# A new explicit step order for the change from layer 1 to layer 2 of a four-layer graph network

## The chip, the cores and the metric

The kernel runs on one core of a Trainium2 chip: TensorE (PE), VectorE (DVE), ScalarE (ACT), GpSimd (POOL) and SyncE (SP), each with its own in-order queue of instructions. The metric is the device time of one execution in microseconds.

## The reference

Sixteen graphs of 512 nodes with 256 features and an adjacency matrix of labels go through four layers, one after the other. Layer 0 is a transformer encoder (two layer norms, attention with 8 heads, an MLP with GELU); layer 1 is attention with 8 heads and one layer norm behind it, without an MLP; layer 2 is attention with one head; layer 3 is a gated label-wise aggregation. The change touches only the passage from layer 0 to layer 1 (the first and the second layer). Cut to what is computed there, with `x` the graph's rows:

```python
# layer 0
nx = _ln(x, ln1_g, ln1_b)
q, k, v = heads(nx @ wq + bq), heads(nx @ wk + bk), heads(nx @ wv + bv)
bias = jnp.where(adj > 0, 0.1 * edge * adj, -jnp.inf)[:, None]
attn = jax.nn.softmax(q @ k.T / np.sqrt(HD) + bias, axis=-1)
x1 = x + (merge(attn @ v) @ wo + bo)
n2 = _ln(x1, ln2_g, ln2_b)
x = x1 + jax.nn.gelu(n2 @ w1 + b1, approximate=False) @ w2 + b2
# layer 1: no norm ahead, no MLP
q, k, v = heads(x @ Wq + bq), heads(x @ Wk + bk), heads(x @ Wv + bv)
attn = jax.nn.softmax(masked(q @ k.T * scale), axis=-1)
x = _ln(x + merge(attn @ v) @ Wo + bo) * gamma + beta
```

## The kernel before

`encoder_phase` runs layers 0 and 1 as one stream of 32 passes: pass g below 16 is graph g in layer 0, pass g from 16 on is graph g - 16 in layer 1. These texts call a pass a graph and number it 0 to 31. Two graphs' buffers exist (`g % 2`), so that neighbours overlap.

A graph's work has three parts. **Prep**: x is loaded (loadx), a residual copy is made on GpSimd (res), x is normalised in layer 0, turned on TensorE (turna.0, .1) and split in a high and a low half on ScalarE and VectorE (fhia, floa); then the products qk.0 to .3 and v.0, .1, whose results ScalarE and VectorE split again (qhi, qlo, val). **Heads**: 32 items, 8 heads by 4 tiles of 128 queries. Item i is a score matmul (L804) from `stack` tiles that SyncE fills (stack0.h, stack1.h, L745), a row step on VectorE that adds the mask and takes the maximum (L1015), an exponential on ScalarE (L900), four turns on TensorE (L811), a copy of the turned tile by ScalarE or VectorE (L906, L1023), and per four items a mix with the values (L824). **Tail**: the inverse sums (inv, wide, spread, scale), project, x1; in layer 0 then the second norm (stats2, rstd2, norm2, turnb, fhib, flob), up.0 to .7, eight GELUs on ScalarE (L951), their split (hi on GpSimd, L786; lo on VectorE, L1070), down.0 to .3 with sum.0 to .3 (L1078), and the store.

The order of the steps on each engine is written out explicitly. `ORDERS_0` and `ORDERS_1` are the repeating pattern of a layer; `ORDERS_0_TO_1` lists the passage step by step with the graph behind an @ (`gelu.0@15`). `work(engine)` yields layer 0's pattern without the steps that the list names, then the list, then layer 1's pattern without them. In layer 0's pattern a graph's eight GELUs follow each other with only copies between them.

An engine takes its steps strictly in this order and waits on semaphores for what a step needs. The waits that matter here: a score waits for its stack tile and for the row step three items back; a row step waits for the turn four items back; a turn waits for its exponential and for the copy two items back; the results of all UNITS (up, down, turna, qk, v and so on) go to two PSUM banks in turn (`claim`), so a unit waits until the unit two back is read: up.2 waits for gelu.0, turna.0@17 behind up.7@15 waits for gelu.6. gelu.4 to .7 wait for the split of gelu.0 to .3. On SyncE, loadx.0@g waits for res.0@(g-1); res.0@g on GpSimd waits for store.0@(g-2) to land, and the store for sum.3. The activation functions Exp and Gelu need different tables on ScalarE; an ACT_TABLE_LOAD stands in the program ahead of each first activation behind a change between the two.

Of the kernel before, what the change touches and what calls it, by code (L numbers as in the profile page):

```python
# [70 lines left out]
def by_graph(orders):  # L71
# [105 lines left out]
        score.4@17 score.5@17 score.6@17 turn.1@17 turn.2@17 score.7@17 turn.3@17 score.8@17 turn.4@17 turn.5@17
        score.9@17 mix.0@17 score.10@17 spread.0@16 spread.1@16 score.11@17 turn.6@17 turn.7@17 down.2@15
        turn.8@17 score.12@17 mix.1@17 turn.9@17 down.3@15 score.13@17 score.14@17 score.15@17 turn.10@17
        turn.11@17 score.16@17 turn.12@17 mix.2@17 score.17@17 project.0@16 turn.13@17 score.18@17 turn.14@17  # L180
        score.19@17 project.1@16 turn.15@17 turn.16@17 score.20@17 score.21@17 turn.17@17 score.22@17 turn.18@17
        turn.19@17 turna.0@18 turna.1@18 score.23@17 mix.3@17 score.24@17 turn.20@17 qk.0@18 qk.1@18 turn.21@17
        score.25@17 score.26@17 turn.22@17 score.27@17 turn.23@17 mix.4@17 v.0@18 qk.2@18 score.28@17 turn.24@17
        turn.25@17 qk.3@18 score.29@17 turn.26@17 turn.27@17 score.30@17 score.31@17 mix.5@17 turn.28@17
        turn.29@17 mix.6@17 turn.30@17 turn.31@17 mix.7@17 score.0@18 score.1@18 score.2@18 v.1@18 score.3@18
        turn.0@18 score.4@18 spread.0@17 score.5@18 turn.1@18 score.6@18 spread.1@17 turn.2@18 score.7@18
        turna.0@19 score.8@18 turn.3@18 turn.4@18 score.9@18 score.10@18 turn.5@18 score.11@18 mix.0@18
        turn.6@18 turn.7@18 turna.1@19 score.12@18 turn.8@18 score.13@18 mix.1@18 turn.9@18 score.14@18
        score.15@18 turn.10@18 qk.0@19 qk.1@19 score.16@18 turn.11@18 score.17@18 turn.12@18 project.0@17
        turn.13@18 score.18@18 mix.2@18 turn.14@18 turn.15@18 score.19@18 score.20@18 project.1@17 turn.16@18  # L190
        score.21@18 turn.17@18 score.22@18 mix.3@18 turn.18@18 score.23@18 turn.19@18 score.24@18 turn.20@18
# [21 lines left out]
        exp.6@17 wide.0@16 exp.7@17 copy.5@17 exp.8@17 copy.6@17 exp.9@17 exp.10@17 exp.11@17 copy.8@17
        exp.12@17 mixhi.0@16 mixhi.1@16 copy.10@17 copy.11@17 exp.13@17 exp.14@17 exp.15@17 exp.16@17 copy.13@17
        exp.17@17 exp.18@17 copy.15@17 copy.16@17 exp.19@17 exp.20@17 copy.18@17 exp.21@17 exp.22@17 fhia.0@18
        fhia.1@18 raw.0@17 copy.20@17 exp.23@17 qhi.0@18 exp.24@17 qhi.1@18 copy.21@17 copy.23@17 exp.25@17
        val.0@18 exp.26@17 exp.27@17 copy.25@17 exp.28@17 copy.26@17 exp.29@17 exp.30@17 copy.28@17 exp.31@17
        copy.30@17 wide.0@17 copy.31@17 qhi.2@18 qhi.3@18 raw.1@17 exp.0@18 exp.1@18 val.1@18 exp.2@18 copy.0@18
        exp.3@18 copy.1@18 exp.4@18 exp.5@18 copy.3@18 exp.6@18 exp.7@18 copy.5@18 exp.8@18 copy.6@18 fhia.0@19
        exp.9@18 fhia.1@19 exp.10@18 copy.8@18 mixhi.0@17 mixhi.1@17 exp.11@18 exp.12@18 qhi.0@19 copy.10@18  # L220
        qhi.1@19 copy.11@18 exp.13@18 exp.14@18 exp.15@18 copy.13@18 exp.16@18 exp.17@18 copy.15@18 exp.18@18
        exp.19@18 copy.16@18 exp.20@18 exp.21@18 copy.18@18 raw.0@18 copy.20@18 exp.22@18 val.0@19 copy.21@18
# [1510 lines left out]
```

How the kernel before makes its waits and increments, by code:

```python
        @block.sync  # L373
        def _(sp):
            for n, ((src, _, _), raw) in enumerate(zip(weights, places)):
                sp.dma_start(raw, src.rearrange("(t p) m -> p t m", p=P)).then_inc(loaded[n], 16)
            for src, to in vectors:
                sp.dma_start(to, src).then_inc(vectors_loaded, 16)
            sp.wait_ge(vectors_loaded, 16 * len(vectors))
# [1 line left out]
        @block.scalar  # L381
        def _(act):
            for n, ((_, hi, _), raw) in enumerate(zip(weights, places)):
                act.wait_ge(loaded[n], 16)
                act.activation(hi[:], raw, ACT.Copy).then_inc(made_hi, 1)
# [1 line left out]
        @block.vector  # L387
        def _(dve):
            for n, ((_, hi, lo), raw) in enumerate(zip(weights, places)):
                dve.wait_ge(made_hi, n + 1)
                dve.tensor_tensor(lo[:], raw, hi[:].bitcast(F32), ALU.subtract).then_inc(made_lo, 1)
            dve.wait_ge(made_lo, len(weights))
# [1 line left out]
        @block.gpsimd  # L394
        def _(pool):
            pool.memset(power[:], -0.5)
            pool.memset(ident[:], 0.0).then_inc(made, 1)
            pool.wait_ge(made, 1)
            pool.affine_select(out=ident[:], in_=ident[:], compare_op=ALU.not_equal, fill=1.0, base=0,
                               pattern=[[-1, P]], channel_multiplier=1).then_inc(made, 1)
            pool.wait_ge(made, 2)
            for n, other in enumerate(others):
                pool.tensor_copy(other[:], ident[:]).then_inc(made, 1)
            pool.wait_ge(made, 2 + len(others))
```

## Time and profile before

| | us |
|---|---|
| median of 3 runs (3133.56 to 3139.17) | 3136.2 |
| profiled execution | 3134.77 |
| its span, first to last instruction | 3132.7 |

The page shows busy time by engine, the groups of instructions and the DMA issues. The windows give the same for chosen stretches, the timeline single instructions. A wait is the idle time of an engine, put down to the instruction that released it. The granted clock of TensorE is 1.00 at 2.4 GHz and 0.50 at 1.2 GHz; a value between is a mean over a stretch. The last inverse sums of pass 31 (L1026) start at 1909.5 us; layers 2 and 3 follow.

### The profile page before, as it was taken

How to read it: one execution, taken by the hardware profiler on the slowest of the kernel's cores; microseconds unless marked ns; L12 is line 12 of the kernel's file. 1: busy time of each engine (PE TensorE's matmuls, PEld its weight loads, DVE VectorE, ACT ScalarE, POOL GpSimd, SP SyncE). 2: the span in 40 equal slices, each digit the busy share in tenths (PEclk: the TensorE clock that was granted, in tenths of full speed). 3: DMA queues.
4: the chain of work that ended last, by engine and by line, in shares of the span. 5: the costliest groups of instructions: out<-in, count | busy, mean ns of one | idle time of the engine just before them, and what ended most of it. 6: DMA issues, size and time to landing. Idle time of an engine off the chain costs nothing. (4 is left out here: it accounts for less than half of the span.)

```text
span 3132.7 us, 68679 instructions
## 1 busy us (share of the span) xinstructions
PE 2941.0 (94%) x25104; PEld 2534.0 (81%) x25104; DVE 2273.6 (73%) x5399; ACT 1886.8 (60%) x3967; POOL 409.0 (13%) x414
## 2 busy tenths in 40 slices
...
GB/s 124 102 89 91 117 112 113 98 89 89 110 121 106 116 75 61 118 132 138 127 131 139 126 133 66 55 62 80 74 121 9 46 55 28 55 55 28 55 34 14
DMA packets 194391, 273.58 MB, mean 87 GB/s; under 512 B 22928, under 2 KB 103440, under 8 KB 194064
## 3 DMA queue, kind: packets, MB, share of 16 engines
...
## 5 line engine op out<-in xcount | busy, mean ns | idle before, releaser
L1015 DVE CUSTOM_DVE_ANT_0 l_prob<-l_score_bank,l_bias 128x512 f32<-128x512 f32 x1024 | 687.1, 685 | 111.3 <-PE l_score_bank L804 51.7
L900 ACT ACTIVATE l_prob<-l_prob,l_low 128x512 f32<-128x512 f32 x1024 | 730.7, 717 | 54.2 <-DVE l_low L1015 53.0
L811 PE MATMUL l_turn_bank<-l_ident,l_prob 128*128 128x128 f32 x4096 | 607.0, 276 | 18.7 <-ACT l_probT L906 7.6
L811 PEld LDWEIGHTS l_turn_bank<-l_ident,l_prob 128*128 128x128 f32 x4096 | 480.5, 141 | 116.7 <-issue 31.9
L804 PE MATMUL l_score_bank<-l_stack 128*128 128x512 f32 x1024 | 429.9, 452 | 16.0 <-DMA l_stack<-l_parts 11.1
L906 ACT ACTIVATE l_probT<-l_turn_bank 128x512 f32<-128x512 f32 x640 | 377.0, 593 | 91.9 <-PE l_turn_bank L811 88.9
L1023 DVE COPY l_probT<-l_turn_bank 128x512 f32<-128x512 f32 x384 | 262.5, 684 | 50.4 <-PE l_turn_bank L811 50.2
L824 PE MATMUL l_mix_bank<-l_probT,l_value 128*32 128x128 f32 x8192 | 277.3, 276 | 2.6 <-ACT l_probT L906 2.6
L824 PEld LDWEIGHTS l_mix_bank<-l_probT,l_value 128*32 128x32 f32 x8192 | 208.5, 110 | 56.0 <-issue 49.1
L1524 PE MATMUL l_bank<-l_mapped_hi,l_mask 128*128 128x258 f32 x1024 | 239.8, 284 | 11.1 <-DVE l_mapped_lo L1618 6.4
L804 PEld LDWEIGHTS l_score_bank<-l_stack 128*128 128x128 f32 x1024 | 183.4, 191 | 47.1 <-issue 21.3
L900 ACT ACTIVATION_READ_ACCUMULATOR l_prob<-l_prob,l_low 128x1 f32 x1024 | 197.8, 193 | 0.0
L1524 PEld LDWEIGHTS l_bank<-l_mapped_hi,l_mask 128*128 128x128 f32 x1024 | 180.5, 189 | 19.6 <-issue 17.6
L1523 PE MATMUL l_bank<-l_mapped_lo,l_mask 128*128 128x256 f32 x768 | 193.9, 281 | 0.0
L1579 ACT ACTIVATE l_mapped_hi<-l_bank 128x512 fp32r<-128x512 f32 x128 | 76.5, 598 | 177.1 <-PE l_bank L354 177.1
L352 PE MATMUL l_dense<-l_w2h,l_hidden 128*128 128x256 f32 x512 | 146.2, 286 | 0.6 <-ACT l_value L983 0.6
L354 PE MATMUL l_dense<-l_w2l,l_hidden 128*128 128x256 f32 x512 | 144.8, 283 | 0.0
L353 PE MATMUL l_dense<-l_w2h,l_hidden 128*128 128x256 f32 x512 | 144.7, 283 | 0.0
L1523 PEld LDWEIGHTS l_bank<-l_mapped_lo,l_mask 128*128 128x128 f32 x768 | 144.7, 188 | 0.0
L1618 DVE TENSOR_TENSOR l_mapped_lo<-l_bank,l_mapped_hi 128x512 fp32r<-128x512 f32 x128 | 85.2, 684 | 75.8 <-ACT l_mapped_hi L1579 75.4
L786 POOL CAST l_hidden<-l_gelu 128x512 fp32r<-128x512 f32 x128 | 84.5, 686 | 348.9 <-PE l_dense L354 285.3
L1070 DVE TENSOR_TENSOR l_hidden<-l_gelu,l_hidden 128x512 fp32r<-128x512 f32 x128 | 101.6, 830 | 38.9 <-POOL l_hidden L786 38.8
...
## 6 DMA issues: line engine op xcount, KB each, us to landing
l_stack<-l_parts SPq DMA_DIRECT2D x1024, 128.0 KB, 2.4
...
l_x_sb<-x SPq DMA_DIRECT2D x48, 512.0 KB, 4.0
x<-l_xres SPq DMA_DIRECT2D x32, 512.0 KB, 3.0
l_bias<-no_edge SPq DMA_DIRECT2D x32, 512.0 KB, 4.9
no_edge<-l_edge SPq DMA_DIRECT2D x16, 512.0 KB, 7.5
x_t<-l_hid_t SPq DMA_DIRECT2D x16, 512.0 KB, 2.8
l_hid_in<-x_t SPq DMA_DIRECT2D x16, 512.0 KB, 7.2
```

Of the source, the lines that this page charges most:

```text
L352: pe.matmul(out, lh, rh, start=first, stop=False)
L353: pe.matmul(out, ll, rh, start=False, stop=False)
L354: return pe.matmul(out, lh, rl, start=False, stop=last)
L804: pe.matmul(score_bank[:, n % SCORES], stack[a][:, 0, h, q * P:(q + 1) * P], stack[a][:, 1, h], start=True, stop=True).then_inc(scores, 1)
L811: mm = pe.transpose(turn_bank[:, n % 2, b * P:(b + 1) * P], prob[:, n % 4, b * P:(b + 1) * P], ident[:])
L824: mm = pe.matmul(mix_bank[HD * h:HD * (h + 1), 0, q * P:(q + 1) * P], value[s][:, b, HD * (GH * a + h):HD * (GH * a + h + 1)], probT[:, qu ...
L900: act.activation(prob[:, n % 4], prob[:, n % 4], ACT.Exp, bias=low[s][:, column(i):column(i) + 1], scale=-1.0, accum_out=total[s][:, colum ...
L906: act.activation(probT[:, n // GH % 2, n % GH], turn_bank[:, n % 2], ACT.Copy)\
L1015: dve.tensor_tensor_reduce(prob[:, n % 4], score_bank[:, n % SCORES], edges(g)[:, q], -HEAD_SCALE, 3e38, ALU.add, ALU.min, low[s][:, colum ...
L1023: dve.tensor_copy(probT[:, n // GH % 2, n % GH], turn_bank[:, n % 2]).then_inc(copied_dve, 1)
L1523: pe.matmul(bank[s][:, m, 0:D], near, mapped_lo[s][:, b, d % 2], start=False, stop=False)
L1524: mm = pe.matmul(bank[s][:, m, 0:D + 2], near, mapped_hi[s][:, b, d % 2], start=b == 0, stop=b == NT - 1)
```

## The change

`ORDERS_0_TO_1` is replaced by another list of the same kind: 255 instead of 351 steps on TensorE, 228 instead of 274 on ScalarE, 215 instead of 257 on VectorE, 18 instead of 25 on GpSimd and 44 instead of 50 on SyncE. Steps that are no longer in the list come where the repeating patterns put them. Nothing is computed otherwise. The diff, cut to the parts that the texts speak of:

```diff
--- before.py
+++ after.py
@@ -154,115 +154,93 @@
 
...
-        turn.12@15 turnb.0@14 turnb.1@14 score.17@15 turn.13@15 mix.2@15 score.18@15 score.19@15 up.0@14 up.1@14
-        turn.14@15 turn.15@15 up.2@14 up.3@14 up.4@14 up.5@14 score.20@15 turn.16@15 up.6@14 up.7@14 score.21@15
-        turna.0@16 turn.17@15 turna.1@16 score.22@15 turn.18@15 mix.3@15 down.0@14 qk.0@16 qk.1@16 score.23@15
...
-        score.30@15 turn.27@15 score.31@15 down.3@14 qk.3@16 mix.5@15 turn.28@15 turn.29@15 score.0@16 mix.6@15
-        turn.30@15 turn.31@15 score.1@16 score.2@16 score.3@16 v.1@16 mix.7@15 spread.0@15 turn.0@16 score.4@16
...
-        turn.12@16 score.16@16 score.17@16 mix.2@16 turn.13@16 turnb.0@15 turnb.1@15 score.18@16 turn.14@16
-        score.19@16 turn.15@16 score.20@16 turn.16@16 up.0@15 score.21@16 turn.17@16 up.1@15 score.22@16
-        turn.18@16 turn.19@16 up.2@15 score.23@16 mix.3@16 up.3@15 score.24@16 turn.20@16 turn.21@16 score.25@16
-        up.4@15 score.26@16 turn.22@16 up.5@15 score.27@16 turn.23@16 up.6@15 score.28@16 turn.24@16 up.7@15
-        turna.0@17 mix.4@16 turna.1@17 turn.25@16 qk.0@17 qk.1@17 score.29@16 turn.26@16 v.0@17 qk.2@17
-        down.0@15 turn.27@16 score.30@16 score.31@16 mix.5@16 turn.28@16 turn.29@16 mix.6@16 turn.30@16
...
+        up.7@14 score.21@15 turna.0@16 score.22@15 score.23@15 mix.3@15 turna.1@16 down.0@14 turn.17@15
+        turn.18@15 qk.0@16 turn.19@15 turn.20@15 score.24@15 score.25@15 qk.1@16 turn.21@15 score.26@15
...
+        score.1@16 turn.29@15 score.2@16 turn.30@15 down.3@14 turn.31@15 score.3@16 turn.0@16 score.4@16
+        score.5@16 mix.6@15 spread.0@15 turn.1@16 qk.3@16 score.6@16 turn.2@16 mix.7@15 spread.1@15 score.7@16
+        turn.3@16 score.8@16 score.9@16 v.1@16 turn.4@16 score.10@16 turn.5@16 mix.0@16 turn.6@16 score.11@16
+        turn.7@16 project.0@15 turn.8@16 score.12@16 score.13@16 turn.9@16 project.1@15 score.14@16 turn.10@16
+        turn.11@16 score.15@16 mix.1@16 score.16@16 score.17@16 turn.12@16 turn.13@16 mix.2@16 turn.14@16
+        score.18@16 turn.15@16 score.19@16 score.20@16 turnb.0@15 turnb.1@15 turn.16@16 mix.3@16 turn.17@16
+        score.21@16 score.22@16 turn.18@16 up.0@15 turn.19@16 score.23@16 score.24@16 turn.20@16 score.25@16
+        up.1@15 score.26@16 score.27@16 turn.21@16 up.2@15 up.3@15 up.4@15 up.5@15 up.6@15 up.7@15 turn.22@16
+        turna.0@17 mix.4@16 turna.1@17 score.28@16 down.0@15 turn.23@16 qk.0@17 turn.24@16 qk.1@17 turn.25@16
+        turn.26@16 score.29@16 down.1@15 score.30@16 turn.27@16 v.0@17 score.31@16 turn.28@16 mix.5@16
...
+        score.3@17 turn.0@17 score.4@17 score.5@17 turn.1@17 turn.2@17 down.2@15 score.6@17 score.7@17
+        score.8@17 turn.3@17 turn.4@17 down.3@15 score.9@17 turn.5@17 score.10@17 spread.0@16 turn.6@17 v.1@17
+        score.11@17 turn.7@17 score.12@17 turn.8@17 mix.0@17 turn.9@17 score.13@17 score.14@17 score.15@17
+        turn.10@17 spread.1@16 turn.11@17 mix.1@17 turn.12@17 score.16@17 score.17@17 score.18@17 turn.13@17
+        mix.2@17 turn.14@17 project.0@16 turn.15@17 score.19@17 turna.0@18 turna.1@18 score.20@17 turn.16@17
...
     "act": """
...
-        exp.15@15 exp.16@15 exp.17@15 gelu.0@14 gelu.1@14 copy.15@15 gelu.2@14 exp.18@15 gelu.3@14 exp.19@15
-        gelu.4@14 gelu.5@14 copy.16@15 exp.20@15 gelu.6@14 gelu.7@14 fhia.0@16 fhia.1@16 exp.21@15 copy.18@15
-        raw.0@15 exp.22@15 qhi.0@16 qhi.1@16 copy.20@15 exp.23@15 exp.24@15 copy.21@15 exp.25@15 copy.23@15
...
-        copy.11@16 exp.13@16 exp.14@16 copy.13@16 fhib.0@15 exp.15@16 fhib.1@15 exp.16@16 exp.17@16 copy.15@16
-        copy.16@16 exp.18@16 exp.19@16 gelu.0@15 exp.20@16 gelu.1@15 copy.18@16 exp.21@16 exp.22@16 gelu.2@15
-        raw.0@16 exp.23@16 gelu.3@15 copy.20@16 copy.21@16 exp.24@16 exp.25@16 gelu.4@15 exp.26@16 gelu.5@15
-        copy.23@16 exp.27@16 gelu.6@15 exp.28@16 fhia.0@17 gelu.7@15 fhia.1@17 copy.25@16 qhi.0@17 qhi.1@17
...
+        exp.14@15 copy.13@15 exp.15@15 exp.16@15 gelu.0@14 gelu.1@14 copy.15@15 gelu.2@14 gelu.3@14 gelu.4@14
+        gelu.5@14 copy.16@15 gelu.6@14 gelu.7@14 fhia.0@16 exp.17@15 exp.18@15 raw.0@15 fhia.1@16 exp.19@15
+        exp.20@15 copy.18@15 qhi.0@16 exp.21@15 qhi.1@16 exp.22@15 copy.20@15 exp.23@15 copy.21@15 exp.24@15
...
+        fhib.1@15 exp.18@16 copy.16@16 exp.19@16 copy.18@16 exp.20@16 exp.21@16 exp.22@16 gelu.0@15 freshhi.3@16
+        gelu.1@15 raw.0@16 gelu.2@15 gelu.3@15 gelu.4@15 gelu.5@15 copy.20@16 gelu.6@15 gelu.7@15 fhia.0@17
+        copy.21@16 exp.23@16 fhia.1@17 exp.24@16 exp.25@16 exp.26@16 copy.23@16 qhi.0@17 qhi.1@17 exp.27@16
+        copy.25@16 copy.26@16 exp.28@16 exp.29@16 exp.30@16 val.0@17 exp.31@16 copy.28@16 copy.30@16 exp.0@17
...
     "dve": """
...
+        x1.0@15 row.12@16 row.13@16 copy.9@16 x1.1@15 row.14@16 stats2.0@15 row.15@16 row.16@16 copy.12@16
+        row.17@16 norm2.0@15 copy.14@16 row.18@16 row.19@16 flob.0@15 flob.1@15 row.20@16 copy.17@16 row.21@16
+        row.22@16 copy.19@16 row.23@16 row.24@16 row.25@16 lo.0@15 lo.1@15 lo.2@15 lo.3@15 copy.22@16 floa.0@17
+        freshlo.3@16 floa.1@17 sum.0@15 row.26@16 copy.24@16 qlo.0@17 qlo.1@17 row.27@16 row.28@16 row.29@16
+        sum.1@15 row.30@16 lo.4@15 copy.27@16 row.31@16 lo.5@15 copy.29@16 lo.6@15 row.0@17 row.1@17 inv.0@16
+        lo.7@15 row.2@17 qlo.2@17 row.3@17 copy.2@17 row.4@17 qlo.3@17 row.5@17 row.6@17 copy.4@17 sum.2@15
...
     "pool": """
-        rstd2.0@14 addb2.0@14 hi.0@14 hi.1@14 hi.2@14 hi.3@14 hi.4@14 hi.5@14 hi.6@14 hi.7@14 res.0@16
-        rstd2.0@15 addb2.0@15 hi.0@15 hi.1@15 hi.2@15 hi.3@15 hi.4@15 hi.5@15 hi.6@15 hi.7@15 res.0@17
-        rstd2.0@16 res.0@18 rstd2.0@17
+        hi.4@14 hi.5@14 hi.6@14 hi.7@14 res.0@16 rstd2.0@15 hi.0@15 hi.1@15 addb2.0@15 hi.2@15 hi.3@15 hi.4@15
+        hi.5@15 hi.6@15 hi.7@15 res.0@17 rstd2.0@16 res.0@18
     """,
     "sp": """
-        loadw.0@16 loadw.1@16 loadw.2@16 loadw.3@16 storeedge.0@15 loadx.0@16 loadrows.0@16 loadbias.0@16
-        stack1.0@15 stack1.2@15 stack1.1@15 stack1.3@15 stack0.2@16 stack0.1@16 stack0.3@16 stack0.0@16
-        loadbias.0@17 store.0@14 stack1.0@16 stack1.2@16 stack1.3@16 loadx.0@17 stack1.1@16 stack0.2@17
-        stack0.1@17 stack0.3@17 stack0.0@17 loadbias.0@18 stack1.0@17 stack1.2@17 stack1.3@17 stack1.1@17
-        store.0@15 loadx.0@18 store.0@16 stack0.2@18 stack0.1@18 stack0.3@18 stack0.0@18 loadx.0@19
-        loadbias.0@19 stack1.0@18 stack1.2@18 stack1.3@18 stack1.1@18 stack0.2@19 stack0.1@19 stack0.3@19
-        stack0.0@19 store.0@17
+        loadw.0@16 loadw.1@16 loadw.2@16 loadw.3@16 loadrows.0@16 loadbias.0@16 loadx.0@16 stack1.0@15
+        stack1.2@15 stack1.1@15 stack1.3@15 stack0.1@16 stack0.0@16 stack0.2@16 stack0.3@16 stack1.1@16
+        store.0@14 stack1.0@16 stack1.2@16 loadx.0@17 loadbias.0@17 stack1.3@16 stack0.1@17 stack0.0@17
+        stack0.2@17 stack0.3@17 stack1.1@17 stack1.2@17 store.0@15 stack1.3@17 stack1.0@17 loadx.0@18
+        loadbias.0@18 stack0.3@18 stack0.2@18 stack0.0@18 stack0.1@18 loadbias.0@19 store.0@16 stack1.3@18
+        loadx.0@19 stack1.1@18 stack1.2@18 stack1.0@18
     """,
 }
```

## Rows read from the trace of the kernel before

**Rows 1.** The page: busy time (us, share, count), one group of instructions, one DMA issue.

```profile
PE 2941.0 (94%) x25104; PEld 2534.0 (81%) x25104; DVE 2273.6 (73%) x5399; ACT 1886.8 (60%) x3967; POOL 409.0 (13%) x414
...
L906 ACT ACTIVATE l_probT<-l_turn_bank 128x512 f32<-128x512 f32 x640 | 377.0, 593 | 91.9 <-PE l_turn_bank L811 88.9
...
x<-l_xres SPq DMA_DIRECT2D x32, 512.0 KB, 3.0
```

**Rows 2.** Windows, one per graph: length, busy us (instructions) by engine, clock, DMA share, GB/s.

```profile
995.60:1063.10 67.50, 67.50 (x659) 59.10 (x657) 56.28 (x133) 52.73 (x111) 12.43 (x14) 1.00 0.41 105
1063.10:1143.20 80.10, 74.77 (x688) 63.92 (x686) 54.11 (x124) 63.77 (x125) 11.52 (x12) 0.98 0.44 117
1143.20:1233.10 89.90, 70.73 (x653) 55.60 (x651) 43.38 (x108) 70.02 (x125) 8.44 (x8) 0.91 0.23 54
1233.10:1293.40 60.30, 55.75 (x582) 47.51 (x582) 45.95 (x113) 44.43 (x99) 9.24 (x8) 1.00 0.42 110
1293.40:1334.90 41.50, 40.78 (x435) 34.71 (x429) 38.79 (x102) 37.47 (x89) 3.04 (x3) 1.00 0.54 135
...
1378.90:1422.90 44.00, 44.00 (x507) 37.50 (x505) 40.56 (x106) 40.76 (x98) 3.55 (x4) 1.00 0.53 133
```

**Rows 3.** Line L951, the whole run: who waited for it (us, times).

```profile
  PE l_dense L352: 10.4, 7
  PE l_dense L793: 6.4, 3
```

**Rows 4.** Waits of TensorE in 1092 to 1120: us in total, times, longest.

```profile
PE l_dense L352 <- ACT l_gelu L951: 4.3, 3, 2.3
```

**Rows 5.** Waits of TensorE in 1180 to 1240, the two longest.

```profile
PE l_dense L352 <- ACT l_gelu L951: 6.1, 4, 2.6
PE l_dense L793 <- ACT l_gelu L951: 5.9, 2, 3.0
```

**Rows 6.** Timeline of ScalarE: start us, us, line, operation (L900 exponential, L951 GELU).

```profile
1177.18 1.28 ACT L900 ACT_TABLE_LOAD   x1
1178.47 0.72 ACT L900 ACTIVATE l_prob<-l_prob,l_low 128x512 f32<-128x512 f32 x1
...
1179.31 1.28 ACT L951 ACT_TABLE_LOAD   x1
1180.60 0.69 ACT L951 ACTIVATE l_gelu<-l_dense,l_b 128x512 f32<-128x512 f32 x1
```

**Rows 7.** Timeline of TensorE: start us, us, line (L352 of two ups, L804 score, L811 turn).

```profile
1092.27 0.39 PE L352 MATMUL l_dense<-l_feats,l_w1h 128*128 128x512 f32 x1
...
1093.64 0.39 PE L352 MATMUL l_dense<-l_feats,l_w1h 128*128 128x512 f32 x1
...
1125.56 0.48 PE L804 MATMUL l_score_bank<-l_stack 128*128 128x512 f32 x1
1125.87 0.60 PE L811 MATMUL l_turn_bank<-l_ident,l_prob 128*128 128x128 f32 x4
1126.23 0.71 PE L804 MATMUL l_score_bank<-l_stack 128*128 128x512 f32 x2
```

**Rows 8.** Groups by line on ScalarE: busy us, mean ns, idle before.

```profile
L951 ACT ACT_TABLE_LOAD x26 | 33.4, 1283 | 0.5
L900 ACT ACT_TABLE_LOAD x26 | 33.4, 1283 | 0.5
```

**Rows 9.** Line L745 in 1130 to 1240: issue ns min/median/max, time to landing.

```profile
L745 SPq DMA_DIRECT2D l_stack<-l_parts x41: 585/597/1634, 1129.9 to 1239.6; - x41
...
DMA to landing us min/median/max: 2.3/2.3/4.8
```

**Rows 10.** Timeline of GpSimd: res of graph 16.

```profile
1143.75 2.38 POOL L774 TENSOR_TENSOR l_xres<-l_x_sb,l_edge 128x1024 f32<-128x1024 f32 x1 [15.49 <-issue]
```

**Rows 11.** Windows of 5 us, columns as in rows 2.

```profile
1160.00:1165.00 5.00, 3.95 (x53) 2.91 (x51) 5.00 (x18) 3.54 (x8) 0.38 (x2) 1.00 0.00 0
...
1210.00:1215.00 5.00, 3.85 (x13) 3.14 (x14) 0.69 (x1) 1.59 (x3) 0.00 (x0) 0.50 0.00 0
```

More of the change, by code:

```diff
@@ L177 @@
[L177 to L191, printed above, removed]
@@ L192 @@
-        v.0@19 score.25@18 turn.21@18 turn.22@18 score.26@18 qk.2@19 score.27@18 turn.23@18 score.28@18
-        turn.24@18 mix.4@18 turn.25@18 qk.3@19 score.29@18 mix.5@18 turn.26@18 score.30@18 turn.27@18
-        score.31@18
+        up.7@14 score.21@15 turna.0@16 score.22@15 score.23@15 mix.3@15 turna.1@16 down.0@14 turn.17@15
+        turn.18@15 qk.0@16 turn.19@15 turn.20@15 score.24@15 score.25@15 qk.1@16 turn.21@15 score.26@15
+        down.1@14 turn.22@15 mix.4@15 turn.23@15 score.27@15 score.28@15 turn.24@15 score.29@15 turn.25@15
@@ new lines @@
+        v.0@16 turn.26@15 score.30@15 score.31@15 mix.5@15 score.0@16 turn.27@15 qk.2@16 turn.28@15 down.2@14
+        score.1@16 turn.29@15 score.2@16 turn.30@15 down.3@14 turn.31@15 score.3@16 turn.0@16 score.4@16
+        score.5@16 mix.6@15 spread.0@15 turn.1@16 qk.3@16 score.6@16 turn.2@16 mix.7@15 spread.1@15 score.7@16
+        turn.3@16 score.8@16 score.9@16 v.1@16 turn.4@16 score.10@16 turn.5@16 mix.0@16 turn.6@16 score.11@16
+        turn.7@16 project.0@15 turn.8@16 score.12@16 score.13@16 turn.9@16 project.1@15 score.14@16 turn.10@16
@@ L195 @@
+        v.0@18 turn.28@17 qk.2@18 qk.3@18 score.0@18 score.1@18 score.2@18 turn.29@17 turn.30@17 mix.6@17
+        turn.31@17 score.3@18 score.4@18 spread.0@17 turn.0@18 score.5@18 mix.7@17 turn.1@18 score.6@18
+        turn.2@18 score.7@18 v.1@18 turn.3@18 score.8@18 score.9@18 turn.4@18 spread.1@17 turn.5@18 score.10@18
+        turn.6@18 mix.0@18 score.11@18 turn.7@18 score.12@18 turna.0@19 turn.8@18 turna.1@19 turn.9@18 mix.1@18
     """,
     "act": """
-        copy.0@15 mixhi.1@14 val.0@15 exp.3@15 copy.1@15 exp.4@15 qhi.3@15 freshhi.0@16 freshhi.1@16 exp.5@15
@@ L213 @@
[L213 to L222, printed above, removed]
@@ new lines @@
+        copy.31@16 exp.1@17 exp.2@17 qhi.2@17 copy.0@17 copy.1@17 qhi.3@17 exp.3@17 raw.1@16 exp.4@17 exp.5@17
+        copy.3@17 exp.6@17 wide.0@16 exp.7@17 copy.5@17 exp.8@17 copy.6@17 exp.9@17 val.1@17 exp.10@17
+        mixhi.0@16 exp.11@17 copy.8@17 exp.12@17 copy.10@17 exp.13@17 copy.11@17 exp.14@17 mixhi.1@16 exp.15@17
+        copy.13@17 exp.16@17 exp.17@17 exp.18@17 copy.15@17 fhia.0@18 fhia.1@18 copy.16@17 exp.19@17 exp.20@17
+        copy.18@17 qhi.0@18 exp.21@17 qhi.1@18 exp.22@17 copy.20@17 raw.0@17 copy.21@17 exp.23@17 exp.24@17
@@ L225 @@
+        exp.25@17 copy.23@17 exp.26@17 copy.25@17 exp.27@17 exp.28@17 copy.26@17 exp.29@17 exp.30@17 val.0@18
+        exp.31@17 copy.28@17 qhi.2@18 qhi.3@18 wide.0@17 copy.30@17 exp.0@18 exp.1@18 copy.31@17 copy.0@18
+        exp.2@18 exp.3@18 copy.1@18 exp.4@18 exp.5@18 exp.6@18 copy.3@18 raw.1@17 val.1@18 copy.5@18 exp.7@18
+        copy.6@18 exp.8@18 exp.9@18 fhia.0@19 exp.10@18 fhia.1@19
     """,
     "dve": """
-        mixlo.0@14 row.5@15 mixlo.1@14 copy.2@15 row.6@15 row.7@15 qlo.3@15 freshlo.0@16 freshlo.1@16 x1.0@14
@@ L228 @@
-        copy.4@15 row.8@15 x1.1@14 stats2.0@14 row.9@15 row.10@15 freshlo.2@16 copy.7@15 row.11@15 row.12@15
-        row.13@15 copy.9@15 norm2.0@14 row.14@15 row.15@15 row.16@15 flob.0@14 flob.1@14 copy.12@15 row.17@15
-        copy.14@15 lo.0@14 row.18@15 lo.1@14 row.19@15 lo.2@14 lo.3@14 row.20@15 row.21@15 floa.0@16 floa.1@16
-        copy.17@15 row.22@15 sum.0@14 qlo.0@16 row.23@15 qlo.1@16 row.24@15 copy.19@15 sum.1@14 row.25@15
-        lo.4@14 lo.5@14 lo.6@14 lo.7@14 copy.22@15 row.26@15 row.27@15 sum.2@14 row.28@15 copy.24@15 row.29@15
@@ L233 @@
-        row.30@15 copy.27@15 row.31@15 qlo.2@16 inv.0@15 sum.3@14 qlo.3@16 copy.29@15 row.0@16 row.1@16 row.2@16
-        row.3@16 scale.0@15 row.4@16 scale.1@15 row.5@16 mixlo.0@15 copy.2@16 mixlo.1@15 row.6@16 row.7@16
-        row.8@16 copy.4@16 x1.0@15 row.9@16 x1.1@15 row.10@16 copy.7@16 row.11@16 freshlo.3@16 stats2.0@15
-        row.12@16 copy.9@16 row.13@16 row.14@16 norm2.0@15 row.15@16 copy.12@16 row.16@16 row.17@16 flob.0@15
-        copy.14@16 flob.1@15 row.18@16 row.19@16 row.20@16 row.21@16 copy.17@16 row.22@16 copy.19@16 lo.0@15
@@ L243 @@
-        row.14@17 row.15@17 copy.12@17 row.16@17 x1.0@16 row.17@17 copy.14@17 row.18@17 x1.1@16 row.19@17
-        row.20@17 row.21@17 copy.17@17 row.22@17 stats2.0@16 copy.19@17 floa.0@18 floa.1@18 row.23@17 row.24@17
-        norm2.0@16 qlo.0@18 qlo.1@18 row.25@17 row.26@17 copy.22@17 row.27@17 copy.24@17 row.28@17 row.29@17
-        copy.27@17 row.30@17 row.31@17 copy.29@17 inv.0@17 qlo.2@18 row.0@18 row.1@18 qlo.3@18 row.2@18 row.3@18
-        row.4@18 scale.0@17 row.5@18 copy.2@18 row.6@18 row.7@18 row.8@18 scale.1@17 copy.4@18 row.9@18
@@ L248 @@
-        row.10@18 copy.7@18 row.11@18 floa.0@19 row.12@18 floa.1@19 copy.9@18 row.13@18 mixlo.0@17 mixlo.1@17
-        row.14@18 qlo.0@19 row.15@18 copy.12@18 row.16@18 qlo.1@19 row.17@18 x1.0@17 copy.14@18 row.18@18
-        row.19@18 x1.1@17 row.20@18 row.21@18 copy.17@18 stats2.0@17 row.22@18 copy.19@18 row.23@18 row.24@18
-        row.25@18 row.26@18 copy.22@18 norm2.0@17 row.27@18 copy.24@18 row.28@18 row.29@18 row.30@18 copy.27@18
+        freshlo.0@16 freshlo.1@16 x1.0@14 copy.4@15 row.8@15 x1.1@14 row.9@15 stats2.0@14 row.10@15 freshlo.2@16
@@ new lines @@
+        copy.7@15 row.11@15 row.12@15 row.13@15 copy.9@15 norm2.0@14 row.14@15 row.15@15 row.16@15 flob.0@14
+        flob.1@14 copy.12@15 row.17@15 copy.14@15 row.18@15 lo.0@14 row.19@15 lo.1@14 lo.2@14 lo.3@14 row.20@15
+        floa.0@16 floa.1@16 copy.17@15 row.21@15 row.22@15 sum.0@14 row.23@15 copy.19@15 qlo.0@16 qlo.1@16
+        row.24@15 row.25@15 row.26@15 copy.22@15 sum.1@14 row.27@15 copy.24@15 row.28@15 lo.4@14 lo.5@14
+        row.29@15 row.30@15 lo.6@14 lo.7@14 row.31@15 row.0@16 inv.0@15 copy.27@15 qlo.2@16 sum.2@14 row.1@16
```

44 lines of the change are left out of this document (20 added, 24 removed).

## The prediction

> **What bounds the kernel now.** I read the page first, then a table of the stretch around the change, then the waits inside it. Over the whole span of 3132.7 us TensorE is busy 94% and ScalarE 60% [rows 1], so on average TensorE sets the time. An average hides a stage, so the second view takes one stretch per graph, each from a graph's first score matmul (counted along L804, 32 to a graph) to the next one's [rows 2]. A graph of layer 0 takes 67.5 us and TensorE is busy for all of it; a graph of layer 1 takes 44.0 us, again all busy. Between them stand the four stretches of graphs 15 to 18: 80.1 + 89.9 + 60.3 + 41.5 = 271.8 us. There TensorE is idle for 5.3, 19.2, 4.6 and 0.7 us, its granted clock is 0.98 and 0.91 in the first two, and ScalarE is busy 63.8 and 70.0 us of those. In these two the roles change for a while: TensorE waits for ScalarE.
>
> For what does it wait? In the whole run TensorE waits 10.4 + 6.4 = 16.8 us for L951, the GELU, ten times in all [rows 3]. 16.3 us of it lies in two short stretches: 4.3 us in 1092 to 1120 [rows 4], 6.1 + 5.9 us in 1180 to 1240 [rows 5]. The fourteen earlier graphs run eight GELUs each too, and TensorE hardly waits for one. What differs is the order on ScalarE: in the two stretches GELU and exponential alternate, and each change of function is a table load of 1.28 us with the next function right behind it [rows 6].
>
> **What the floor is.** From the first score of graph 15 to that of graph 19 TensorE has the heads of four graphs, the tails of two graphs of layer 0 and two of layer 1, and four preparations: two periods of each layer, 2 x 67.5 + 2 x 44.0 = 223.0 us. Counted in the list, two qk steps and one v step more fall into it. An up or a qk step is six matmuls, 1.37 us from one step to the next [rows 7]; v is twelve of half the width, and I estimate 1.4 us. The floor is 227.2 us, in both orders, for the same TensorE steps lie between these two points before and after. The excess now is 271.8 - 227.2 = **44.6 us**, and no order can give back much more than that.
>
> **The change, part by part.** No step is added or removed. The order differs over 339 TensorE, 267 ScalarE, 252 VectorE, 3 GpSimd and 45 SyncE steps.
>
> *Table loads.* In the list before, ScalarE goes 52 times from exponential to GELU or back; the trace has 26 + 26 loads [rows 8], so the count is what the chip does. In the list after it goes 32 times: one GELU run per graph, for 14 and 15 too. 20 x 1.28 = 25.7 us leave ScalarE, all in the two stretches named. Off TensorE's path they would be worth nothing; the waits above say that they are on it.
>
> *The stall at graph 14's GELUs.* After the change these eight stand as the earlier graphs' do, only copies between them, and TensorE's order up to up.6@14 is that of the steady layer. The steady stretch shows what that costs: 67.50 of 67.50 us busy [rows 2]. I take 0.
>
> *The stall at graph 15's GELUs.* Here the new order has no twin in the trace, so I walk it. ScalarE has exp.18 to exp.22 with two copies, a load and gelu.0: 5 x 0.72 + 2 x 0.59 + 1.28 + 0.69 = 6.8 us, or 7.4 with an exponential at 0.84, its start to the next load's [rows 1, 6]. TensorE can go on 0.8 us after exp.18 begins and has four turns, five scores, up.0 and up.1 before up.2: 4 x 0.36 + 5 x 0.31 + 2 x 1.37 = 5.7 [rows 7]. It stands at up.2 at 6.5 and waits 0.3 to 0.9; I take 0.6. Then six ups, 8.2 us, run beside six GELUs and two copies, 5.3 us: TensorE sets the pace. Behind up.7 ScalarE needs gelu.7, fhia.0, copy.21, a load and exp.23, 3.9 us, before turn.23 can go. TensorE has three turn-like steps, a score and down.0 (24 half-width matmuls, two ups, 2.7 us): 4.1 us, and a mix on top. That hides it. If down.0 were held by floa.0 on VectorE, the cover goes and up to 2.7 us come; I take 0.
>
> *SyncE.* Its queue is in order, and two stores move ahead of stack transfers. stack1.3@16 now stands behind loadx.0@17, which waits for GpSimd's res.0@16, which waits for store.0@14 to land. From the end of qk.3@16: qhi and qlo 1.4, four issues 2.4, the store 0.6 and its landing 3.0, res 2.4, two loads 1.2, four issues 2.4, landing 2.3 [rows 1, 9, 10]: score.19@16 can start after 15.7 us. TensorE has 13 scores, 14 turns, a spread, v and two projects (1.4 each) between, 13.6 us, and four mixes. Without the mixes 2.1 us are missing, with them none. Likewise store.0@15 now stands ahead of stack1.3@17 and stack1.0@17: the sum 0.7, the store 0.6, eight issues 4.8 and a landing, 8.4 us, against 7.2 us and two mixes: 0 to 1.2. I take 1.5 for both. The weight loads and loadrows stand ahead of stack1@15 before and after and cost nothing more.
>
> *VectorE.* x1, stats2 and norm2 of graph 15 lie among heads in both orders. In 1160 to 1165 VectorE is busy 5.00 of 5.00 us and TensorE 3.95 [rows 11]. That stays; I take 2 us (0 to 4).
>
> *GpSimd.* addb2.0@15 moves between the second and the third cast: 2.4 us that delay hi.2; gelu.6 wants it four ups, 5.5 us, later. Nothing.
>
> *The clock.* 0.98 of 80.1 and 0.91 of 89.9 us [rows 2] are 1.6 + 8.1 = 9.7 us of clock not granted. In 1210 to 1215, behind the last stall, the grant was 0.50, its lower level of 1.2 GHz, with TensorE already busy 3.85 of 5 us [rows 11]. Where the waits go, this goes.
>
> *What is left over.* The waits for GELU (16.8) and half to all of the clock (5 to 9.7) name 22 to 26 of the 44.6 us. Some 20 are steps that merely follow each other more slowly. In the two stretches without a GELU, 60.3 + 41.5 = 101.8 us were taken for two periods of layer 1 and some 8 us of late downs; about 6 us of that is excess. I take 6 for the same cause after the change (0 to 20).
>
> **Sum.** 0 + 0.6 + 0 + 1.5 + 2 + 6 = 10.1 us above the floor, 237.3 us, against 271.8: **34.5 us less**. The profiled execution took 3134.8 us, 2.1 over its span; it becomes 3100.3. The median of the runs shown, 3136.2, lies 1.4 above it, so I predict **3102 us**. With every low end the gain is 44.6; with every high end (0.9 + 2.7 + 3.3 + 4 + 20 = 30.9 over the floor) it is 13.7.
>
> **Rivals.** *Half a gain.* The new order piles graph 15's GELUs into one run, in which no head goes on for 11 us; the heads behind it may lack scores in flight, and the 20 us of slow following stay. Against it speak the down and qk steps laid behind the run. Then 227.2 + 4.1 + 20 = 251.3, a gain of 20.5: 3116 us.
>
> *No change.* TensorE is busy 94% and ScalarE 60% [rows 1]: were TensorE's own work the limit in the stretch too, 25.7 us off ScalarE would bring nothing, and the time would be 3136, within 6. Against it: ScalarE is busy 70.0 of 89.9 us there with TensorE idle for 19.2 [rows 2]. A rule of the Trainium skill is on this rival's side: its page Perfetto Trace Analysis, section Identifying Performance Opportunities, has it that a kernel is in general improved at its most-contended engine, told by occupancy. By that rule the result is no gain; the trace of this stretch does not agree, TensorE's 16.8 us of waits for GELU standing against it.
>
> *Slower.* One mechanism: the SyncE chain above. res.0@16 also stands in front of rstd2.0@15 and all eight casts on GpSimd, so if store.0@14 lands late, score.19@16 and the whole tail of 15 wait. The margin is about 2 us either way; beyond it each microsecond costs one, and it takes 34.5 + 6.3 = 41 us of lateness to end over 0.2% slower. Late by 60 us, one graph of this stretch, it would give 3162 us. Nothing in the rows suggests it: sum.3@14 needs down.3@14, which TensorE does ahead of the last turn of graph 15.
>
> **How the numbers follow.** The forecast (gain 27 to 44) has 0.74, half a gain (6 to 27) 0.17, no change 0.04, slower 0.03, a gain over 44 us 0.02. The range 3093 to 3119 holds the forecast and most of the half gain; both extreme sums at once are left out. Faster by over 0.2%, 6.3 us, which is about what a measurement of this kernel can tell from no change: 0.93; within: 0.04; slower: 0.03.
>
> **What would show it.** After: 16 + 16 table loads; TensorE's wait for GELU under 3 us in all; stretches of graphs 15 to 18 summing to 232 to 245 us, with a clock of 0.99 or more; layers 2 and 3 untouched. Wrong if TensorE's waits for a stack transfer or for VectorE grow by more than 5 us in this stretch, or if it still idles behind graph 15's GELUs.

## The result, and the profile after

The changed kernel takes 3093.72 us (median of 4 runs, 3088.84 to 3095.82) against 3135.19 us of the kernel before in the same session: ratio 0.9864, 95% interval 0.9847 to 0.9881. The forecast was 3102 with a range of 3093 to 3119. The direction held, and so did the account of the table loads; the gain is some 8 us larger than the sum said, and the time lies at the fast end of the range.

The profiled span is 3091.3 us, 41.4 below that of before. Between the first score of graph 15 and that of graph 19 (starts counted along the score line, now L782) lie 229.3 us in place of 271.8, so 42.5 us less: the whole gain is in this stretch. The windows per graph, after; columns as in [rows 2], the graphs 15 to 18 in order:

```profile
1063.80:1127.20 63.40, 62.71 (x614) 53.65 (x612) 47.24 (x115) 51.75 (x112) 11.31 (x12) 1.00 0.48 123
1127.20:1198.00 70.80, 70.68 (x683) 61.57 (x679) 54.73 (x121) 53.45 (x116) 11.98 (x12) 1.00 0.31 81
1198.00:1249.20 51.20, 50.22 (x553) 43.77 (x551) 43.58 (x107) 43.03 (x98) 3.59 (x3) 1.00 0.54 133
1249.20:1293.10 43.90, 43.90 (x506) 37.53 (x504) 40.78 (x105) 40.29 (x94) 4.59 (x4) 1.00 0.55 141
```

TensorE is busy for nearly all of each and its granted clock is 1.00 in all four; before, the first two had 0.98 and 0.91 [rows 2]. The fourth is 2.4 us longer than before because steps have moved into it; that is why only the sum of the four is compared. The same stretch in one window, first the kernel before, then the changed one:

```profile
1063.10:1334.90 271.80, 242.03 (x2348) 201.74 (x2346) 182.23 (x446) 215.69 (x436) 32.24 (x31) 0.96 0.38 98
```

```profile
1063.80:1293.10 229.30, 227.50 (x2347) 196.52 (x2345) 186.33 (x446) 188.52 (x418) 31.48 (x31) 1.00 0.45 115
```

So TensorE's idle time fell from 29.8 to 1.8 us and its busy time, for the same matmuls, from 242.0 to 227.5. Of these 14.5 us about 8 are the clock: in windows of 1 us, busy time times the missing share of the clock adds up to 8.1 us before and 0.0 after. The other 6.4 us no view breaks down. A part of them are the ends of matmuls ahead of a wait: a score is busy for 0.48 us, but where nothing holds it up the next matmul starts 0.31 us behind its start [rows 7], so each wait also leaves some 0.17 us more of busy time. The views of waits have 31 waits before and 3 after; 28 x 0.17 = 4.8 us, an estimate. ScalarE's busy time fell by 27.2 us. The groups that answer to [rows 8] say why: 16 + 16 loads, one pair per graph (the page's form: count, busy us, mean ns, idle before).

```profile
L929 ACT ACT_TABLE_LOAD x16 | 20.5, 1283 | 0.3
L878 ACT ACT_TABLE_LOAD x16 | 20.5, 1283 | 0.3
```

All waits that TensorE has left in the stretch (us in total, times, longest):

```profile
PE l_turn_bank L789 <- DVE l_probT L1001: 1.4, 2, 1.0
PE l_turn_bank L789 <- ACT l_probT L884: 0.3, 1, 0.3
```

No wait for a GELU is among them, where [rows 3] had ten, and none for a stack transfer. Before, beside the 16.8 us for the GELU, the same view of the stretch has twenty-one short waits:

```profile
PE l_mix_bank L824 <- ACT l_probT L906: 2.6, 2, 1.8
PE l_turn_bank L811 <- DVE l_probT L1023: 2.4, 4, 0.9
PE l_turn_bank L811 <- ACT l_probT L906: 2.3, 3, 1.9
PE l_score_bank L804 <- DVE l_low L1015: 1.8, 4, 0.9
PE l_turn_bank L811 <- ACT l_prob L900: 1.0, 3, 0.5
PE l_dense L352 <- issue: 0.9, 2, 0.6
PE l_score_bank L804 <- DMA l_stack<-l_parts: 0.9, 1, 0.9
PE l_dense L352 <- ACT l_value L983: 0.6, 1, 0.6
PE l_dense L352 <- DVE l_parts L1112: 0.2, 1, 0.2
```

The view of who waited for the GELU line, after, has GpSimd alone:

```profile
who waited for it (us, times):
  POOL l_hidden L764: 52.5, 45
```

And the timeline of ScalarE in graph 15's GELUs shows the roles turned round; the bracket is ScalarE's own idle time and what ended it:

```profile
1172.05 0.69 ACT L929 ACTIVATE l_gelu<-l_dense,l_b 128x512 f32<-128x512 f32 x1 [0.34 <-PE l_dense L332]
1173.43 0.69 ACT L929 ACTIVATE l_gelu<-l_dense,l_b 128x512 f32<-128x512 f32 x1 [0.69 <-PE l_dense L332]
1174.79 0.69 ACT L929 ACTIVATE l_gelu<-l_dense,l_b 128x512 f32<-128x512 f32 x1 [0.67 <-PE l_dense L332]
1176.15 0.69 ACT L929 ACTIVATE l_gelu<-l_dense,l_b 128x512 f32<-128x512 f32 x1 [0.67 <-PE l_dense L332]
```

A GELU starts every 1.36 us, the time of one up: TensorE sets the pace and ScalarE waits.

### The profile page after: what moved, and what is told of

Its sections match the earlier page's. It is cut to its first block and busy times, and to the rows that moved or that the text cites. A ratio compares the mean times of both kernels' runs of the same rounds, so it can differ in the third digit from the quotient of the medians.

```text
span 3091.3 us, 68659 instructions
## 1 busy us (share of the span) xinstructions
PE 2926.2 (95%) x25104; PEld 2527.8 (82%) x25104; DVE 2277.4 (74%) x5399; ACT 1857.7 (60%) x3947; POOL 408.6 (13%) x414
## 5 line engine op out<-in xcount | busy, mean ns | idle before, releaser
L782 PE MATMUL l_score_bank<-l_stack 128*128 128x512 f32 x1024 | 427.6, 451 | 12.9 <-DMA l_stack<-l_parts 10.0
L782 PEld LDWEIGHTS l_score_bank<-l_stack 128*128 128x128 f32 x1024 | 182.5, 191 | 41.8 <-issue 20.8
L929 ACT ACTIVATE l_gelu<-l_dense,l_b 128x512 f32<-128x512 f32 x128 | 86.6, 688 | 71.2 <-PE l_dense L332 71.0
L1571 ACT ACTIVATE l_acc<-l_acc 128x512 f32<-128x512 f32 x32 | 20.1, 629 | 177.9 <-DVE l_acc L1627 177.9
```

What stands on the lines that cost most here:

```text
L782: pe.matmul(score_bank[:, n % SCORES], stack[a][:, 0, h, q * P:(q + 1) * P], stack[a][:, 1, h], start=True, stop=True).then_inc(scores, 1)
```

## The experiments

The forecast left 10.1 us above its floor of 227.2; the run left 2.1. The question was where the other 8 us went, and behind it what the 44.6 us of excess before were made of. Each run below is read by the stretch from graph 15 to graph 19. The rest of the span varies by more than the smaller effects: span less stretch lies between 2857.8 and 2867.0 us over all profiles of this study, whichever kernel. Each stretch is read from one profile. The graphs 19 to 29, which no edit touches, take 44.0 to 45.6 us each in these profiles, so a difference of 1 us in the stretch can be scatter.

**The loads alone, in either order.** Two kernels leave the twenty-four (before) or four (after) loads of graphs 14 and 15 out, by giving these two graphs Identity in place of GELU. Either trace then has 14 + 14 loads at the lines of GELU and exponential, those of the other fourteen graphs, so a change between Identity and Exp loads nothing here:

```diff
-act.activation(gelu[:, i % 4], bank_of("up", i, g), ACT.Gelu, bias=b1[:, i:i + 1])
+act.activation(gelu[:, i % 4], bank_of("up", i, g),
+               ACT.Identity if g in (14, 15) else ACT.Gelu, bias=b1[:, i:i + 1])
```

The kernel before with this edit:

> The kernel before with one edit: ScalarE computes Identity (with the same bias) in place of Gelu for graphs 14 and 15, so that both functions of the passage lie in one table; the MLP of these two graphs is computed with the wrong activation. Every list stays as before, and 24 of the 52 table loads go. Theory A (the loads and what they set off, the clock and the heads' pace behind them, are the whole excess): the stretches of graphs 15 to 18 shrink from 271.8 to 230 to 238 us, 34 to 42 us faster than before, near the changed kernel. Theory B (the loads are worth only the 16.8 us for which TensorE waits for GELU, and the new order of the other steps gives the rest): 250 to 257 us, 15 to 22 us faster than before.

It took 3114.41 us, ratio 0.9925 (0.9905 to 0.9945), and the stretch 246.1 us: 25.7 us less, between what the two theories gave. Its window and TensorE's longest waits:

```profile
1066.60:1312.70 246.10, 233.93 (x2347) 198.12 (x2346) 181.75 (x446) 184.33 (x412) 31.82 (x31) 0.99 0.43 108
```

```profile
PE l_mix_bank L824 <- ACT l_probT L906: 2.6, 2, 1.8
PE l_turn_bank L811 <- DVE l_probT L1024: 2.4, 4, 0.9
PE l_score_bank L804 <- DMA l_stack<-l_parts: 1.9, 2, 1.3
PE l_score_bank L804 <- DVE l_low L1016: 1.8, 4, 0.9
PE l_dense L352 <- ACT l_feats L937: 1.0, 1, 1.0
```

With no table load in the two graphs, 18.9 us above the floor stay: 12.2 idle, in twenty waits of at most 1.8 us each (the five longest entries of ten are shown), 1.7 of clock by windows of 1 us, and 5.0 of other busy time. This is the old order's own, and no consequence of the loads. The changed kernel with the same edit:

> The changed kernel with the same edit: Identity in place of Gelu for graphs 14 and 15, so that its last 4 loads go too; the MLP of these two graphs is computed with the wrong activation. Theory A: its four loads are hidden behind the ups, so the stretches of graphs 15 to 18 stay at 229.3 us, within 1.5 us. Rival (the loads left still cost TensorE their time): 4 x 1.28 = 5.1 us less.

It took 3095.63 us in a single run, and the stretch 228.6 against 229.3 us. The four loads that the new order keeps in these graphs cost 0.7 us or nothing.

**The loads put back into the new order.** One exponential of a single column, of no use to the result, ahead of gelu.1 to .5 of both graphs:

```diff
+if g in (14, 15) and 1 <= i <= 5:
+    j = 5 * (g - 14) + i
+    act.activation(extra[:, j:j + 1], power[:, 0:1], ACT.Exp)
 act.activation(gelu[:, i % 4], bank_of("up", i, g), ACT.Gelu, bias=b1[:, i:i + 1])
```

> The changed kernel with one addition: ahead of gelu.1 to gelu.5 of graphs 14 and 15 ScalarE does an exponential of one column into a tile that nobody reads. That puts back 20 table loads (52 in all) and hardly any other work; all lists stay as changed. Theory A (loads inside a GELU run are on TensorE's path): per GELU ScalarE needs 0.69 + 0.2 + 2.57 = 3.45 us where an up takes 1.37, so 5 x 2.1 us per run, 21 us in both, and the clock behind it: 20 to 30 us slower than the changed kernel, waits of TensorE for GELU at about 20 us. Theory B (the order of the other steps made the gain): within 4 us of the changed kernel.

It took 3117.04 us, ratio to before 0.9936 (0.9914 to 0.9957); the stretch is 252.8 us, 23.5 above the changed kernel. The wait for GELU is back, and with it a clock of 0.96:

```profile
PE l_dense L330 <- ACT l_gelu L933: 13.9, 10, 2.4
```

```profile
1066.20:1319.00 252.80, 237.47 (x2348) 200.44 (x2346) 184.59 (x446) 216.05 (x448) 30.21 (x31) 0.96 0.41 105
```

The four corners in one table (us of the stretch):

| | with some twenty extra loads | without |
|---|---|---|
| old order | 271.8 | 246.1 |
| new order | 252.8 | 229.3 (228.6 with none at all) |

The loads are worth 25.7 in the old and 23.5 in the new order; the order itself 19.0 with loads and 16.8 to 17.5 without. In these four corners the gain is the sum of two parts that hardly depend on each other. The twenty loads put back stand inside the runs of GELUs, though, and the old order's beside exponentials that TensorE wants; how closely the two prices of the loads agree may be chance.

**The loads taken away by ScalarE's list alone.** The kernel before, with GELUs gathered on ScalarE and nothing else moved (here graph 14's, the lines broken anew; graph 15's stand in two runs):

```diff
-exp.15@15 exp.16@15 exp.17@15 gelu.0@14 gelu.1@14 copy.15@15 gelu.2@14 exp.18@15 gelu.3@14 exp.19@15
-gelu.4@14 gelu.5@14 copy.16@15 exp.20@15 gelu.6@14 gelu.7@14 fhia.0@16 fhia.1@16 exp.21@15 copy.18@15
+exp.15@15 exp.16@15 gelu.0@14 gelu.1@14 copy.15@15 gelu.2@14 gelu.3@14 gelu.4@14 gelu.5@14 copy.16@15
+gelu.6@14 gelu.7@14 exp.17@15 fhia.0@16 exp.18@15 fhia.1@16 exp.19@15 exp.20@15 exp.21@15 copy.18@15
...
```

> The kernel before with ScalarE's list alone edited: the GELUs of graph 14 stand in one run, those of graph 15 in two runs, as far as TensorE's old list allows it; 34 loads instead of 52, all other lists as before. Theory A (the loads carry the gain, whatever the other lists): 25 to 38 us faster than before. Theory C (ScalarE's run needs TensorE's ups in a run too; with heads between the ups the wait moves from GELU to the turns and scores whose exponentials now stand behind the run): 8 to 24 us faster, with new waits of TensorE for L900 or L906 in the stretch.

The trace has 34 loads in place of 52, and the kernel took 3130.92 us: ratio 0.9982 (0.9973 to 0.9992). The stretch is 266.9 us, only 4.9 less, under the low end of what was expected. 18 loads less, 23.1 us of ScalarE's work, brought a fifth of that: TensorE's list still wants the turns between the ups, and their exponentials now stand behind the GELUs:

```profile
PE l_turn_bank L811 <- ACT l_prob L900: 6.2, 4, 3.2
PE l_turn_bank L811 <- ACT l_probT L906: 4.5, 3, 4.1
PE l_dense L352 <- ACT l_gelu L951: 3.7, 1, 3.7
PE l_score_bank L804 <- DMA l_stack<-l_parts: 3.2, 1, 3.2
```

Of the wait for GELU (16.8 us [rows 3]) 3.7 are left; most of the rest turned into waits for exponentials and copies. Under TensorE's old list this gathering on ScalarE brings little; another one was not tried.

**SyncE's list, alone.** First the changed kernel with SyncE's old list (two of its lines):

```diff
-stack0.2@17 stack0.3@17 stack1.1@17 stack1.2@17 store.0@15 stack1.3@17 stack1.0@17 loadx.0@18
-loadbias.0@18 stack0.3@18 stack0.2@18 stack0.0@18 stack0.1@18 loadbias.0@19 store.0@16 stack1.3@18
+stack0.1@17 stack0.3@17 stack0.0@17 loadbias.0@18 stack1.0@17 stack1.2@17 stack1.3@17 stack1.1@17
+store.0@15 loadx.0@18 store.0@16 stack0.2@18 stack0.1@18 stack0.3@18 stack0.0@18 loadx.0@19
...
```

> The changed kernel with SyncE's list alone put back to that of before. Numbers are the stretch from the first score of pass 15 to that of pass 19: 271.8 us before, 229.3 after, 246.1 in the kernel before without the twenty extra table loads. Theory S (the old SyncE list is itself a part of the 19 us that stay in the old order without the loads): the stretch grows by 3 to 8 us, to 232 to 237, with waits of TensorE for the stack's transfers. Theory R (those 19 us are the order of the three engines of the heads, and SyncE only follows): 229 to 231, with at most 1 us of waits for the stack.

It took 3121.54 us in a single run; the stretch is 259.4 us, 30.1 above the changed kernel and far beyond both theories. TensorE waits for the stack. What the longest of these waits, 12.0 us, had in front of it stands on SyncE's queue in 1235 to 1280:

```profile
PE l_score_bank L783 <- DMA l_stack<-l_parts: 22.0, 4, 12.0
```

```profile
SPq L728 <- DVE l_xres L1040: 24.4, 1, 24.4
```

```profile
1264.51 0.36 SPq L728 DMA_DIRECT2D x<-l_xres  x1
1264.99 10.38 SPq L724 DMA_DIRECT2D l_stack<-l_parts  x16
```

L728 is the store of graph 16, which this list puts ahead of stack0 of graph 18. In the new order graph 16's tail ends later against graph 18's prep (in the kernel before, this store is issued at 1277.84 and the transfers follow at 1279.20; in the changed kernel the transfers are issued from 1235.62 and the store at 1248.74). SyncE stands for 24.4 us at the store, and the sixteen transfers that the next scores want leave only behind it. The changed list puts the store behind them. The other three waits, 10 us in all, were not followed up; 7.5 us of the 30.1 are clock, by windows of 1 us. Then the reverse, the old order without the loads but with the changed kernel's SyncE and GpSimd lists:

> The kernel before with Identity in place of Gelu for graphs 14 and 15 (so those two graphs' MLP has another activation and the twenty loads are gone), and with the changed kernel's SyncE and GpSimd lists; TensorE, ScalarE and VectorE keep the old order. Stretch of passes 15 to 18; 246.1 us with the old lists. Theory S: 238 or less, most of the 19 us over the unhindered 227.2 gone. Theory R: 244 to 246, the 1.9 us of waits for the stack's transfers gone at most.

The stretch is 260.6 us, 14.5 longer than with the old lists; TensorE waits 7.6 us for the stack and 5.0 for loaded rows. On SyncE's queue store.0@15, which the changed list puts ahead of stack1.3@17 and stack1.0@17, now stands for 16.0 us:

```profile
PE l_score_bank L802 <- DMA l_stack<-l_parts: 7.6, 2, 6.8
SPq L747 <- DVE l_xres L1077: 16.0, 1, 16.0
```

Neither theory had this sign: either SyncE list cost time under the other order. What GpSimd's list has to do with it, which was moved in this run too, is not separated.

**Room at single places.** Two steps moved back in the old order without the loads, to give their copies time:

```diff
-turn.31@16 mix.7@16 score.0@17 score.1@17 score.2@17 score.3@17
+turn.31@16 score.0@17 score.1@17 score.2@17 mix.7@16 score.3@17
-turn.31@17 mix.7@17 score.0@18 score.1@18 score.2@18
+turn.31@17 score.0@18 score.1@18 score.2@18 mix.7@17
```

> The kernel before with Identity in place of Gelu for graphs 14 and 15 (another activation in those two MLPs, no extra loads), and with two steps of TensorE's list moved: mix.7 of graphs 16 and 17, which stand directly behind the last turn of their graph, are put behind the first three scores of the next graph. Stretch of passes 15 to 18; 246.1 us without the move. Theory R (the old order leaves too little TensorE work between a step and the one that needs its copy, so TensorE waits there, and room given at such a place is gained): the waits at turn.31 and mix.7 of these graphs, 4.4 us in all, go; 241 to 243. Theory B (ScalarE and VectorE are themselves too late in this stretch, and a wait taken away at one place comes back at the next): 245 to 247.

The stretch got longer than either theory gave, 251.3 us. The mix's waits for copies (2.6) are gone from the list of waits, but score.0, now next, waits for its transfer:

```profile
PE l_score_bank L804 <- DMA l_stack<-l_parts: 5.2, 2, 3.1
PE l_turn_bank L811 <- DVE l_probT L1024: 2.4, 4, 0.9
PE l_dense L352 <- DVE l_parts L1113: 1.4, 1, 1.4
```

By these lines the mix had been cover for the transfer. Of the 5.2 us more only 1.5 are idle time; 4.3 are clock (6.0 us of it against 1.7, by windows of 1 us). The opposite edit, in the changed kernel, takes room away at the same two places:

```diff
-turn.31@16 score.2@17 mix.6@16 mix.7@16
+mix.6@16 turn.31@16 mix.7@16 score.2@17
-turn.31@17 score.3@18 score.4@18 spread.0@17 turn.0@18 score.5@18 mix.7@17
+turn.31@17 mix.7@17 score.3@18 score.4@18 spread.0@17 turn.0@18 score.5@18
```

> The changed kernel with room taken away at two places of TensorE's list: mix.7 of graphs 16 and 17 directly behind turn.31 of its graph, as in the list of before (in the changed kernel one score and mix.6 stand between for graph 16, six steps for graph 17). Stretch of passes 15 to 18; 229.3 us without the edit. Theory R (what stays of the 19 us in the old order without the loads comes from such places, where TensorE's next step wants a copy that was begun one step before): TensorE waits for the copies of turn.31, 1 to 2 us at each place as in the old order, and the stretch takes 231 to 233. Theory B (the copies are late for another reason, and the place of the step does not matter): 229 to 230. Theory S (what follows a mix, the next graph's transfers, has the time back): waits for the copies of 2 to 4 us appear, but the next graph's scores need less waiting, 229 to 231.

The stretch takes 233.1 us, 3.8 more and a little over what Theory R gave; the waits for copies of turned tiles are back (the whole time of this single run, 3093.02 us, does not show the 3.8 us, which are less than the rest of the span varies by):

```profile
PE l_mix_bank L801 <- ACT l_probT L883: 2.0, 2, 1.3
PE l_turn_bank L788 <- ACT l_probT L883: 1.4, 2, 1.1
```

Last, the longest wait that the changed kernel has left (1.0 us), taken out on VectorE:

```diff
-copy.7@17 row.12@17 mixlo.0@16 copy.9@17 row.13@17
+copy.7@17 row.12@17 copy.9@17 mixlo.0@16 row.13@17
```

> The changed kernel with two steps of VectorE's list exchanged: copy.9 of graph 17 ahead of mixlo.0 of graph 16, since the longest wait that TensorE has left in the stretch (1.0 us, turn.11 of graph 17) is for that copy. Stretch of passes 15 to 18; 229.3 us without the exchange. Theory R (room at the place of a wait is gained): 228 to 228.6. Theory B (a wait taken away comes back elsewhere, here at the project of graph 16 or a later copy): 229 to 230.

The waits for VectorE's copies fall from 1.4 to 0.4 us, and the stretch takes 228.6 us (229.3). That is what Theory R gave, but it can be scatter, and so can the time of this single run, 3092.62 us.

## What the prediction had right, and the step that failed

**What bounds the kernel, and the loads: right.** 16 + 16 loads came, the waits for GELU went from 16.8 us to none, and the clock with them. In the old order the loads are worth 25.7 us, with the waits and the clock that they cost; the prediction had 22 to 26 for these. The rival of no change is refuted: 28.0 us of idle TensorE went, while TensorE's share of the whole span moved from 94% to 95% only. The rule that the prediction put beside this rival, from the Trainium skill, page Perfetto Trace Analysis, section Identifying Performance Opportunities (in general, improve the most-contended engine, told by occupancy), does not agree with this measurement where the occupancy is taken over the whole run. Taken for one stretch, occupancy does not single out TensorE: in the second of the four before, TensorE is busy 70.7 and ScalarE 70.0 of 89.9 us [rows 2].

**The floor: right.** 227.2 us was worked out; 228.6 is the least that was measured, without any load in the two graphs.

**GELU stalls: right in size.** 0 and 0.6 were taken, 0 measured. The cover behind up.7 held: the timeline of ScalarE has gelu.7 at 1178.87 and the next exponential at 1182.14, and no turn waited for it.

**The step that failed is "What is left over".** The prediction put some 20 of the 44.6 us of excess down to steps that merely follow each other more slowly. Their size was right: without the loads the old order stays 18.9 us above the floor. Wrong was how much of this would stay in the new order. The prediction took 6 us (0 to 20), read off the two old stretches without a GELU, as if they came with the place. Measured are 2.1 us above the floor for everything together, 1.7 of them named waits for copies, so at most 0.4 us is left for this term. That is 5.6 of the 8 us that the sum missed; the others are SyncE's 1.5, GELU's 0.6, and 0.3 if the waits for copies are set against VectorE's 2. So 17 to 19 us of the gain come from the order itself, on top of the loads. For the same reason the four stretches came to 229.3 us, under the 232 to 245 that the prediction named as its sign.

The words "merely follow each other more slowly" missed the cause as well. Besides the 16.8 us for GELU, TensorE was idle for 29.8 - 16.8 = 13.0 us before, in the short waits listed above, for copies, exponentials, row steps, one transfer and a few others. They were waits, and each is short. That they belong to an order that leaves too little between a step and its user is a reading: two such places put into the new order cost 3.8 us, but room given at two places of the old order gained nothing.

**The rival of half a gain**, with the 20 us staying, did not come: they went with the order. But its fear, a run of GELUs that starves the heads, is what happens when ScalarE's list alone is edited (4.9 us of gain). The prediction set TensorE's moved down and qk steps against it; no run tested them alone.

**SyncE.** The chain was walked and given 1.5 us (0 to 3.3); no wait of TensorE for a stack transfer is left, so 0. The prediction was right to walk this queue: the slower rival's mechanism, a store waiting in front of stack transfers, is what both runs with the other SyncE list show. With the old list in the new order the stretch takes 30.1 us more, clock and other waits included.

**What stays open.** Of the 18.9 us in the old order without loads, 12.2 are idle time and 1.7 clock. Of the other 5.0 us some 2.9 can be the ends of matmuls ahead of a wait, by the estimate above (20 waits against 3, 17 x 0.17). Which single steps of the new order take the waits away was not shown: the one attempt to take part of them away by two moved steps failed, and the new lists of TensorE and VectorE were not tried one by one.
